# One block over prologue and both image pairs, and the key-value jobs' element-wise work one pass sooner

## Chip, cores and metric

The kernel runs on the eight cores of one Trainium2 chip. Each core works alone on its own four images; nothing is exchanged between cores. The time of a run is the device time of the slowest core, in microseconds (us). TensorE is called PE here, VectorE DVE, ScalarE ACT, GpSimd POOL; SP is the engine that issues the DMAs. All data are float32.

## What is computed

The reference is a depthwise 3x3 convolution with a residual, and then one block of a Fourier network with Galerkin attention:

```python
def _forward(x, ...):
    x = x + _afno(_ln(x, n1_g, n1_b), afno_w1, afno_b1, afno_w2, afno_b2)
    x = _ln(x, n2_g, n2_b)
    h = x.reshape(Bx, Hx * Wx, C)
    x = x + _galerkin(h, wq, bq, wk, bk, wv, bv, lnk_g, lnk_b, lnv_g, lnv_b, wo, bo).reshape(Bx, Hx, Wx, C)
    x = _ln(x, n3_g, n3_b)
    h = jax.nn.gelu(x @ w_up.T + b_up, approximate=False)
    x = x + h @ w_down.T + b_down
    return x
```

`x` is 32 images of 56x56 pixels with 64 channels. `_afno` takes a real 2-D Fourier transform, sends each frequency through a two-layer block MLP with a relu and a soft threshold, transforms back and adds its input. `_galerkin` normalizes keys and values per head over 8 channels, sums their outer products over all pixels, and applies the result to the queries.

## The kernel before

Two images fill the 128 partitions (2 x 64 channels) and are called a pair; a core has two pairs. The program is three blocks of five hand-written engine programs each. Every engine takes its instructions in the order written and waits on semaphores. A block ends when all engines have reached its end, and after each block stands one more barrier that also clears the semaphores:

```python
nc.all_engine_barrier(sems_to_clear=all_sems)
```

**The prologue** (L588 to L875) loads weights and the first pair's images, convolves them (PE L632, DVE L499), takes the first LayerNorm (LN1) and transforms the rows (PE L666, copies ACT L744 into `flat`). Behind that it folds weights: DVE L839 makes two small tensors from SBUF into SBUF (`w_sel` counts them), PE L688 to L695 multiplies, and DVE L872 to L875 copies the products (`kv_w` to `wq_g`).

**A pair's block** (L887 to L1618) then runs, with nearly all of it on PE in series:
1. 29 transposes of `flat` (PE L915, in eight groups, one PSUM bank each), copied by ACT (L1184, even groups) and DVE (L1342, odd groups); the column transform (PE L922), copied to `parts` (ACT L1192, DVE L1352). SP then moves four quarters of `parts` with four DMAs each (L903, semaphore `m_in`). DVE L1356 adds a constant to one column of `flat`.
2. The block MLP in eight steps, one for each quarter and image (PE L939 and L954, relu on ACT L1203 and DVE L1367, threshold DVE L1378).
3. The inverse transforms, and in one loop over t the second LayerNorm (LN2) and the start of the key-value work. For each group of 8 image rows: PE L1013 and L1023, DVE L1444 adds the residual, ACT L1270 squares, DVE L503 sums, ACT L509 takes the root, DVE L514 and L1455 normalize, PE L1062 transposes, ACT L1277 copies (`x3`).
4. 14 key-value jobs: PE L1033 multiplies into one of six PSUM banks, ACT L1244 squares and L1252 copies, DVE L1418 sums (`kv_sum`), ACT L1259 takes the root, DVE L1428 inverts (`kv_rstd`), POOL L1605 and L405 (or DVE L405 for the jobs in `VALUES_DVE`) make `khat` and `vhat`, and PE L1047 accumulates their product. ACT and DVE do the element-wise work of the first jobs within the loop of LN2, the rest in a loop behind it.
5. Mixing matrix, third LayerNorm, and the MLP in seven chunks (up PE L1119, gelu ACT L1325, down PE L1133, POOL L1615 residual, DVE L1532 output), stored by SP (L908).

In the first pair's block POOL also convolves part of the next pair's images (eight taps, each a product L1589 and a sum L1591), DVE the rest, and LN1 and the row transform of the next pair (PE L563, copies ACT L570) stand at the block's end. The next pair's images are loaded at the block's start (SP L895). After the last pair's block a last block holds only SP's wait for the stores (L1624).

## Time and profile before

| what | value |
|---|---|
| three runs | 369.59, 369.86 (median), 369.97 us |
| the profiled execution | 369.4 us |
| its span on the slowest core (core 0) | 367.6 us |
| spans of the eight cores | 364.6 to 367.6 us |
| PE busy | 337.7 us (92%), 2702 instructions |
| DVE busy | 241.1 us (66%) |
| ACT busy | 220.0 us (60%) |
| POOL busy | 91.1 us (25%) |

The span is the time from a core's first to its last instruction; around it the profiled execution spent another 1.8 us. A busy PE is not a PE at its peak: matmuls are pipelined, and the clock that the chip grants it can fall to half.

### The profile page before, as it was taken

The numbers are of one execution on the slowest core, as the hardware profiler recorded it, in microseconds if no ns is written. First come the engines' busy times: TensorE is split into PE (matmuls) and PEld (weight loads), VectorE is DVE, ScalarE is ACT, GpSimd is POOL, SyncE is SP. The second block draws the span as 40 slices with busy tenths as digits, with TensorE's granted clock in tenths as the row PEclk, the third lists the DMA queues.
The fourth block names the chain that finished last, engine by engine and source line by source line (L and its number), as shares of the span: only waits on it lengthen the run. The fifth ranks groups of instructions, "written<-read, shape, count | busy, mean of one in ns | idle before, by whom it ended". The sixth has DMA issues, their size and how long they took to land. (4 is left out here: it accounts for less than half of the span.)

```text
span 367.6 us, 7012 instructions; the slowest of 8 cores (364.6 to 367.6 us)
## 1 busy us (share of the span) xinstructions
PE 337.7 (92%) x2702; PEld 208.8 (57%) x2702; DVE 241.1 (66%) x444; ACT 220.0 (60%) x451; POOL 91.1 (25%) x103
## 2 busy tenths in 40 slices
PE   0999799999987998999989799999998899899995
PEld 0589772248755876434544694225865688343441
DVE  5967357876598958998545536886579995931211
ACT  1189247761469939657465536776057985785571
POOL 2420089991002831333300000000000670101000
PEclk9999899999999999999999989999999999999999
DMA  7700453000000000001010107000000000000111
GB/s 186 239 4 2 177 115 68 2 2 2 0 2 0 3 2 2 0 0 77 0 52 2 50 18 161 6 0 2 4 0 2 0 2 2 0 0 2 76 50 53
DMA packets 4897, 12.49 MB, mean 34 GB/s; under 512 B 896, under 2 KB 3712, under 8 KB 4608
## 3 DMA queue, kind: packets, MB, share of 16 engines
q1 hardware_dynamic: 4864, 12.04, 11.2%
q8 instruction: 22, 0.36, 0.4%
q14 instruction: 11, 0.09, 0.1%
HBM read 5.50 MB, written 3.21 MB: 24 GB/s over the span
## 5 line engine op out<-in xcount | busy, mean ns | idle before, releaser
L1325 ACT ACTIVATE big<-ps,up_b 128x448 f32<-128x448 f32 x112 | 61.1, 647 | 36.6 <-PE ps L1119 36.4
L1119 PE MATMUL ps<-u_sb,up_w 64*128 64x448 f32 x224 | 50.0, 559 | 2.5 <-ACT u_sb L1305 2.1
L1133 PE MATMUL ps<-big,kept_w 128*64 128x448 f32 x224 | 45.6, 546 | 0.0
L1367 DVE TENSOR_SCALAR big<-ps,kept_w 128x392 f32<-128x392 f32 (+1 forms) x64 | 37.9, 635 | 10.4 <-PE ps L939 9.7
L1203 ACT ACTIVATE big<-ps,kept_w 128x392 f32<-128x392 f32 (+1 forms) x64 | 34.8, 595 | 15.4 <-PE ps L939 13.8
L1615 POOL TENSOR_SCALAR ostage<-u_sb,second_w,y_b 128x448 f32<-128x448 f32 x14 | 18.8, 1344 | 80.7 <-DVE u_sb L1525 56.9
L1119 PEld LDWEIGHTS ps<-u_sb,up_w 64*128 64x128 f32 x224 | 21.1, 186 | 29.0 <-issue 18.5
L939 PE MATMUL ps<-parts,l_w 32*128 32x392 f32 (+1 forms) x256 | 33.4, 550 | 0.0
L1595 POOL MEMSET tk<- 112x8 f32 x14 | 1.6, 113 | 121.8 <-PE ps L1023 121.8
L499 DVE SCALAR_TENSOR_TENSOR x<-xin,first_w,x 128x440 f32<-128x440 f32 (+8 forms) x21 | 30.1, 1435 | 0.5
L1033 PE MATMUL ps<-kv_w,flat 128*112 128x256 f32 x112 | 28.7, 380 | 0.0
L954 PE MATMUL ps<-big,kept_w 128*32 128x392 f32 (+1 forms) x256 | 28.4, 516 | 0.0
L1133 PEld LDWEIGHTS ps<-big,kept_w 128*64 128x64 f32 x224 | 14.6, 136 | 22.3 <-issue 16.5
L1589 POOL TENSOR_SCALAR tap_p<-xin,first_w 128x880 f32<-128x880 f32 (+3 forms) x8 | 19.6, 2451 | 27.1 <-DMA xin<-in_x_dram 26.4
L939 PEld LDWEIGHTS ps<-parts,l_w 32*128 32x128 f32 x256 | 12.0, 183 | 20.3 <-ACT big L1203 15.7
L1605 POOL TENSOR_TENSOR khat<-big,kv_rstd 112x256 f32<-112x256 f32 x28 | 18.0, 647 | 19.2 <-DVE kv_rstd L1428 18.3
L1532 DVE TENSOR_TENSOR ostage<-ps,ostage 128x448 f32<-128x448 f32 x14 | 8.7, 621 | 19.7 <-PE ps L1133 19.4
L503 DVE TENSOR_REDUCE ln_sum<-sq 112x8 f32<-112x512 f32 x28 | 18.8, 677 | 3.1 <-ACT sq L726 2.5
L1525 DVE COPY u_sb<-ps 128x448 f32<-128x448 f32 x12 | 7.5, 622 | 18.8 <-PE ps L1091 18.8
L632 PE MATMUL ps<-xin,ostage 32*32 32x440 f32 (+1 forms) x288 | 11.3, 659 | 8.9 <-DMA xin<-in_x_dram 8.9
L1033 PEld LDWEIGHTS ps<-kv_w,flat 128*112 128x112 f32 x112 | 17.7, 176 | 2.9 <-ACT flat L1277 0.6
L1047 PE MATMUL ps<-khat,vhat 112*128 112x130 f32 x112 | 17.1, 277 | 2.3 <-DVE vhat L405 2.0
(155 smaller groups left out, 635.7 us busy)
## 6 DMA issues: line engine op xcount, KB each, us to landing
parts<-parts SPq DMA_DIRECT2D x24, 98.0 KB, 2.2
xin<-in_x_dram SPq DMA_DIRECT2D x1, 1568.0 KB, 6.9
big<-in_prep_dram SPq DMA_DIRECT2D x1, 1345.0 KB, 12.3
out_dram<-ostage SPq DMA_DIRECT2D x2, 672.0 KB, 3.2
xin<-in_x_dram SPq DMA_DIRECT2D x1, 896.0 KB, 7.1
parts<-parts SPq DMA_DIRECT2D x8, 112.0 KB, 2.3
out_dram<-ostage SPq DMA_DIRECT2D x2, 448.0 KB, 2.5
out_dram<-ostage SPq DMA_DIRECT2D x4, 224.0 KB, 2.0
```

The lines of the kernel that those rows point to most:

```text
L499: dve.scalar_tensor_tensor(to, src, tap_weight(i, row), before, ALU.mult, ALU.add).then_inc(conv_done, 1)
L503: dve.tensor_reduce(ln_sum[0:T2, g * 8:(g + 1) * 8], squares.rearrange("p (n c) -> p n c", c=C), AX_X, ALU.add)\
L939: pe.matmul(bank(job % 6, cols), l1_w[rows, sub * P:(sub + 1) * P], f_mov[rows, b, quarter(n)], start=True, stop=True).then_inc(l1_mm, 1)
L954: mm = pe.matmul(ps[32 * q:32 * q + 32, 6 + step % 2, 0:cols], wt["w_l2"][:, c * 32:(c + 1) * 32], f_hid[:, step % 2, j, 0:cols], start=(h ...
L1033: mm = pe.matmul(ps[0:T2, t % 6, s * 2 * P:(s + 1) * 2 * P], x3[:, at:at + T2], kv_w[:, :], start=True, stop=True)
L1119: pe.matmul(bank(banks[job], CH), up_w[rows, u * P:(u + 1) * P], u_sb[rows, c % U_SLOTS, :], start=True, stop=True).then_inc(up_mm, 1)
L1133: mm = pe.matmul(ps[b * C:(b + 1) * C, down_banks[c], 0:CH], wt["w_down"][:, u * C:(u + 1) * C], m_hid[:, c % 2, 2 * u + b, :], start=(u = ...
L1203: act.activation(f_hid[:, step % 2, c, 0:cols], bank(job % 6, cols), ACT.Relu, bias=wt["b_l1"][:, CHUNK_OF[c]:CHUNK_OF[c] + 1]).then_inc(r ...
L1325: act.activation(m_hid[:, c % 2, j, :], bank(banks[job], CH), ACT.Gelu, bias=up_b[:, j // 2:j // 2 + 1]).then_inc(gelu_out, 1)
L1367: dve.tensor_scalar(f_hid[:, step % 2, c, 0:cols], bank(job % 6, cols), wt["b_l1"][:, CHUNK_OF[c]:CHUNK_OF[c] + 1], 0.0, ALU.add, ALU.max)\
L1589: pool.tensor_scalar(product, src, tap_weight(t, rows[0]), None, ALU.mult).then_inc(tap_out, 1)
L1615: pool.tensor_scalar(ostage[:, c * CH:(c + 1) * CH], u_sb[:, c % U_SLOTS, :], col["n3_g"], y_b[:, :], ALU.mult, ALU.add).then_inc(res_out, 1)
```

## The change

All programs of an engine (prologue, first pair, second pair) stand behind each other in one block. The barriers between them are gone, one stands at the end, behind SP's wait for the stores. The semaphores are no longer cleared in between: some get a copy for each pair, the others count on. Where a barrier had stood, single waits take its place: the first transposes wait for the seven copies into `flat`, the group of the folded weights' bank waits for `fold_out`, the second pair's group in bank 1 for the last output of the first pair. The transposes go in the order `ZT_ORDER`. The second pair's images are loaded as soon as the first pair's convolution has read its own, and POOL's taps follow. The last quarter of the last down product of the first pair is issued behind the row transform. Each image's half of a quarter of `parts` has a semaphore of its own. Key-value products use seven PSUM banks in place of six. ACT and DVE take up the key-value jobs' work one pass sooner in the loop of LN2, DVE's inverses move into the loop too, and the values of job 0 go from DVE to POOL. The lines that only change their indentation or the count they wait for are left out.

```diff
+ZT_ORDER = (0, 2, 1, 3, 4, 5, 6, 7)
+KV_BANKS = (7, 0, 1, 2, 3, 4, 5)
-VALUES_DVE = tuple(range(0, KV_JOBS, 3)) + (KV_JOBS - 1,)
+VALUES_DVE = tuple(range(3, KV_JOBS, 3)) + (KV_JOBS - 1,)
...
-        nc.all_engine_barrier(sems_to_clear=all_sems)
...
+            def pair_sync(sp):
+                    sp.wait_ge(conv_mm, 1)
+                    sp.wait_ge(conv_done, len(DVE_ROWS) * len(TAPS))
                     sp.dma_start(xin[:, :], x[pair + 1, :, :]).then_inc(x_in, 16)
...
-                                sp.dma_start(*moved(b, ri, quarter(n))).then_inc(m_in[n], 16)
+                            sp.dma_start(*moved(b, ri, quarter(n))).then_inc(m_in[n][b], 16)
...
+            def pair_tensor(pe):
-                    for g, (first, n) in enumerate(KW_JOBS):
+                pe.wait_ge(spectrum_copied, NT // 4)
+                for g in ZT_ORDER:
+                    first, n = KW_JOBS[g]
+                    if pair > 0 and g == DOWN_BANKS[False][NCH - 1]:
+                        pe.wait_ge(o_out, groups_done)
+                    if pair == 0 and g == FOLD_BANK:
+                        pe.wait_ge(fold_out, 1)
...
-                        if b == 0 and sub == 0:
-                            pe.wait_ge(m_in[n], 64)
+                    if sub == 0:
+                        pe.wait_ge(m_in[n][b], 32 * (pair + 1))
...
-                        pe.wait_ge(x3_out, min(t + 1, NCH))
-                        if t >= 6:
-                            pe.wait_ge(kc_out, t - 5)
+                    held = KV_BANKS[t % len(KV_BANKS)]
+                    pe.wait_ge(x3_out, groups_done + max(t // 2 + 1, held + 1 if held < NCH else 0))
+                    if t >= len(KV_BANKS):
+                        pe.wait_ge(kc_out, jobs_done + t - len(KV_BANKS) + 1)
...
+                    if t == 0:
+                        pe.wait_ge(x3_out, groups_done + NCH)
...
-                    for u in range(UC):
+                for u in range(UC if final else UC - 1):
                         down(NCH - 1, u)
...
+                    down(NCH - 1, UC - 1)
...
+                    if t >= 6:
+                        kv_deviation(t - 6)
...
-                        if t >= 5:
-                            kv_square(t - 5)
-                            kv_copy(t - 5)
-                        if t >= 7:
-                            kv_deviation(t - 7)
+                    if t >= 4:
+                        kv_square(t - 4)
+                        kv_copy(t - 4)
...
-                        if t >= 7:
-                            kv_squares_sum(t - 7)
+                    if t >= 5:
+                        kv_squares_sum(t - 5)
+                    if t >= 6:
+                        kv_inverse(t - 6)
...
+                    pool.wait_ge(ln1_mm, LN1_BANKS.index(0))
...
-            nc.all_engine_barrier(sems_to_clear=all_sems)
+        nc.all_engine_barrier(sems_to_clear=all_sems)
```

PE's queue at the end of the prologue, before: the last folded products, the two ends of the block, and the first pair's transposes and column transform.

```order
L694 MATMUL ps<-big 128x128
L695 MATMUL ps<-big 128x128
L588 UNCONDITIONAL_BRANCH
L910 UNCONDITIONAL_BRANCH [waits barrier_Pool_Activation_PE_DVE_SP_release]
L915 MATMUL ps<-second_w,flat 112x128 x29
L922 MATMUL ps<-kept_w,tk 128x112 [waits zt_act]
```

The same place in the change, where the lines are numbered anew (L916 is the transpose, L925 the column transform).

```order
L589 MATMUL ps<-big 128x128
L590 MATMUL ps<-big 128x128
L916 MATMUL ps<-second_w,flat 112x128 [waits dw_out]
L916 MATMUL ps<-second_w,flat 112x128 x13
L916 MATMUL ps<-second_w,flat 112x128 [waits fold_out]
L916 MATMUL ps<-second_w,flat 112x128 x14
L925 MATMUL ps<-kept_w,tk 128x112 [waits zt_act_0,kept_in]
```

Both branches went, and the first 14 transposes now wait for the copies into `flat` alone, the others for the folded weights' copies too.

POOL's queue behind its last work on the weights (`kept_w`), before: the taps of the next pair stand behind the barrier.

```order
L614 TENSOR_TENSOR kept_w<-kept_w 128x128 x2
L588 UNCONDITIONAL_BRANCH
L878 ISA [waits barrier_Pool_Activation_PE_DVE_SP_gather]
L1578 UNCONDITIONAL_BRANCH
L1589 TENSOR_SCALAR tap_p<-xin,first_w 128x896 [waits x_in]
L1591 TENSOR_TENSOR x<-xin,tap_p 128x896 [waits tap_out]
```

And in the change (L1598 and L1600 are the taps' products and sums).

```order
L509 TENSOR_TENSOR kept_w<-kept_w 128x128 x2
L1598 TENSOR_SCALAR tap_p<-xin,first_w 128x896 [waits ln1_mm,x_in]
L1600 TENSOR_TENSOR x<-xin,tap_p 128x896 [waits next_tap]
L1598 TENSOR_SCALAR tap_p<-xin,first_w 128x16x55 [waits next_pool]
L1600 TENSOR_TENSOR x<-x,tap_p 128x16x55 [waits next_tap]
```

The taps moved into the prologue; what starts them is the arrival of the next images and three products of LN1.

DVE's queue in the loop of LN2, before, from the normalization (L1455) of the fifth group to that of the seventh and last, and on to the first inverse of a key-value job (L1428; L1418 sums for such a job).

```order
L1455 TENSOR_TENSOR tk<-ps,ln_rstd 112x8x63 [waits ln2_rstd]
L503 TENSOR_REDUCE ln_sum<-sq 112x8 [waits ln2_sq]
L514 RECIPROCAL ln_rstd<-ln_std 112x8 [waits ln2_std]
L1455 TENSOR_TENSOR tk<-ps,ln_rstd 112x8x63 [waits ln2_rstd]
L1418 TENSOR_REDUCE kv_sum<-big 112x64 [waits kv_sqd]
L514 RECIPROCAL ln_rstd<-ln_std 112x8 [waits ln2_std]
L1455 TENSOR_TENSOR tk<-ps,ln_rstd 112x8x63 [waits ln2_rstd]
L1418 TENSOR_REDUCE kv_sum<-big 112x64 [waits kv_sqd]
L1428 RECIPROCAL kv_rstd<-kv_std 112x64 [waits kv_stdd]
```

The same stretch in the change, up to the last normalization (L1462 normalizes, L1425 sums and L1435 inverts for a key-value job).

```order
L1462 TENSOR_TENSOR tk<-ps,ln_rstd 112x8x63 [waits ln2_rstd]
L1425 TENSOR_REDUCE kv_sum<-big 112x64 [waits kv_sqd]
L1435 RECIPROCAL kv_rstd<-kv_std 112x64 [waits kv_stdd]
L460 TENSOR_REDUCE ln_sum<-sq 112x8 [waits ln2_sq]
L471 RECIPROCAL ln_rstd<-ln_std 112x8 [waits ln2_std]
L1462 TENSOR_TENSOR tk<-ps,ln_rstd 112x8x63 [waits ln2_rstd]
L1425 TENSOR_REDUCE kv_sum<-big 112x64 [waits kv_stdd,kv_sqd]
L1435 RECIPROCAL kv_rstd<-kv_std 112x64 [waits kv_stdd]
L471 RECIPROCAL ln_rstd<-ln_std 112x8 [waits ln2_std]
L1462 TENSOR_TENSOR tk<-ps,ln_rstd 112x8x63 [waits ln2_rstd]
```

Between the fifth group's normalization and the last stand two sums and two inverses of key-value jobs, where one sum stood; one more sum, of job 0, moved ahead of the fifth.

## Rows read from the trace of the kernel before

**Rows 1.** The page's part 2: granted TensorE clock in 40 slices.
```profile
PEclk9999899999999999999999989999999999999999
```

**Rows 2.** Spans and mean granted clock of three of the cores.
```profile
core 0: 367.6 us, clock 0.991
core 2: 365.4 us, clock 1.000
core 5: 367.3 us, clock 0.993
```

**Rows 3.** Timeline of core 0, first barrier: start, us, engine, line, tiles [idle before <-releaser].
```profile
17.75 3.43 PE L632 MATMUL ps<-xin,ostage 32*32 32x440 f32 x96
...
34.21 0.48 DVE L839 TENSOR_SCALAR big<-big,kvb_col 128x128 f32<-128x128 f32 x2
...
35.48 0.61 PE L688 MATMUL ps<-big 128*128 128x256 f32 x2
...
38.43 0.34 DVE L875 SCALAR_TENSOR_TENSOR wq_g<-big,qb,ps 128x128 f32<-128x128 f32 x1
...
40.02 5.02 PE L915 MATMUL ps<-second_w,flat 128*112 128x128 f32 x29 [2.37 <-PEq L878]
```

**Rows 4.** One window of core 0: us, PE busy (x), PEclk, DMA share, GB/s.
```profile
41.00:42.00 1.00, 1.00 (x7) 0.50 1.14 263
```

**Rows 5.** Timeline of PE on core 2, the same stretch.
```profile
40.21 3.35 PE L915 MATMUL ps<-second_w,flat 128*112 128x128 f32 x29 [2.37 <-PEq L878]
...
50.51 2.81 PE L939 MATMUL ps<-parts,l_w 32*128 32x392 f32 x16 [0.49 <-DMA parts<-parts]
```

**Rows 6.** Timeline of core 0 at the end of the first pair.
```profile
198.26 4.73 PE L1133 MATMUL ps<-big,kept_w 128*64 128x448 f32 x24
...
202.92 6.51 PE L563 MATMUL ps<-second_w,tk 112*128 112x116 f32 x56
...
209.47 0.65 ACT L570 ACTIVATE flat<-ps,second_w 128x464 f32<-128x464 f32 x1 [0.24 <-PE ps L563]
211.36 5.00 PE L915 MATMUL ps<-second_w,flat 128*112 128x128 f32 x29 [1.93 <-PEq L1621]
```

**Rows 7.** Timeline of core 1: POOL's taps and DVE L1356.
```profile
51.52 2.07 POOL L1591 TENSOR_TENSOR x<-xin,tap_p 128x896 f32<-128x896 f32 x1
52.56 1.08 DVE L1356 TENSOR_SCALAR flat<-flat,dc_b 128x56 f32<-128x56 f32 x1
```

**Rows 8.** Timeline of core 0: the same, and the second pair's L1356.
```profile
51.76 2.49 POOL L1589 TENSOR_SCALAR tap_p<-xin,first_w 128x880 f32<-128x880 f32 x1
52.08 0.71 DVE L1356 TENSOR_SCALAR flat<-flat,dc_b 128x56 f32<-128x56 f32 x1
...
223.41 0.24 DVE L1356 TENSOR_SCALAR flat<-flat,dc_b 128x56 f32<-128x56 f32 x1
```

**Rows 9.** DMA issues: tiles, queue, count, KB each, median us to landing.
```profile
xin<-in_x_dram SPq DMA_DIRECT2D x1, 1568.0 KB, 6.9
```

**Rows 10.** Waits of PE from 94 to 150 us: total us, times, longest.
```profile
PE ps L1047 <- DVE vhat L405: 1.0, 1, 1.0
```

**Rows 11.** Timeline of core 0, LN2 and first key-value jobs.
```profile
108.67 0.70 DVE L1444 TENSOR_TENSOR ps<-ps,c 112x512 f32<-112x512 f32 x1 [0.31 <-PE ps L1023]
...
111.09 0.69 DVE L503 TENSOR_REDUCE ln_sum<-sq 112x8 f32<-112x512 f32 x1 [0.31 <-ACT sq L1270]
...
115.54 0.49 PEld L1033 LDWEIGHTS ps<-kv_w,flat 128*112 128x112 f32 x3 [0.30 <-ACT flat L1277]
...
117.36 0.65 POOL L1605 TENSOR_TENSOR khat<-big,kv_rstd 112x256 f32<-112x256 f32 x1 [1.01 <-DVE kv_rstd L1428]
117.44 0.67 DVE L1418 TENSOR_REDUCE kv_sum<-big 112x64 f32<-112x512 f32 x1
...
119.03 0.54 DVE L1428 RECIPROCAL kv_rstd<-kv_std 112x64 f32<-112x64 f32 x1
```

**Rows 12.** Timeline of core 0: the last DVE instruction.
```profile
363.69 0.62 DVE L1532 TENSOR_TENSOR ostage<-ps,ostage 128x448 f32<-128x448 f32 x1 [2.38 <-PE ps L1133]
```

More of the change, by code:

```diff
@@ L392, in frequencies @@
                     bank(g, n * T2).rearrange("p (k r h) -> p k r h", r=2, h=H))
-        def wait_values(eng, t):
-            on_dve = sum(job <= t for job in VALUES_DVE)
-            if t in VALUES_DVE:
-                eng.wait_ge(v_dve, on_dve)
-            else:
-                eng.wait_ge(v_pool, t + 1 - on_dve)
         def norm_values(eng, t, done):
@@ L586, in conv_place, with first_sync @@
             return parts[:, r * CH:(r + 1) * CH]
+        def first_sync(sp):
+            sp.dma_start(group_sb["first"][:, :], groups["first"]).then_inc(first_in, 16)
+            for row, n, arrived in X_PARTS:
+                at = slice(row * W, (row + n) * W)
+                sp.dma_start(xin[:, at], x[0, :, at]).then_inc(arrived, 16)
+            sp.dma_start(group_sb["second"][:, :], groups["second"]).then_inc(second_in, 16)
+            sp.dma_start(group_sb["prep"][:, :], groups["prep"]).then_inc(prep_in, 16)
+            sp.dma_start(group_sb["kept"][:, :], groups["kept"]).then_inc(kept_in, 16)
@@ L588, in build @@
+        programs = [pair_programs(pair) for pair in range(PAIRS)]
+        all_sems = range(sems[0].num, sems[-1].num + 1)
+        assert len(all_sems) == len(sems)
         with nc.Block() as block:
@@ L590, in _ @@
             def _(sp):
[L591 to L597 removed]
+                first_sync(sp)
@@ new lines, in _ @@
+                for pair_sync, _, _, _, _ in programs:
+                    pair_sync(sp)
+                sp.wait_ge(stored, 16 * PAIRS * len(STORES))
+            @block.tensor
+            def _(pe):
+                first_tensor(pe)
+                for _, pair_tensor, _, _, _ in programs:
+                    pair_tensor(pe)
+            @block.scalar
+            def _(act):
+                first_scalar(act)
+                for _, _, pair_scalar, _, _ in programs:
+                    pair_scalar(act)
```

1855 lines of the change are left out of this document (927 added, 928 removed).

## The prediction

> **What bounds the kernel now.** I first read the page's slices and the spans by core, then the timeline where the slices show something, and last the waits around it. The row of the granted clock has two dents, at about a ninth and at 57% of the span [rows 1]. Both lie where a barrier stands. In the timeline of core 0 PE finds its first transpose only 2.37 us after its last folded product [rows 3], and 1.93 us after the last row transform of the first pair [rows 6]. Behind the first of these gaps the granted clock is 0.50, which is the level of 1.2 GHz of the two (1.2 and 2.4) [rows 4]: the 29 transposes take 5.02 us. On core 2, after a gap just as long, they take 3.35 us [rows 5]; its mean clock is 1.000 and its span 2.2 us shorter than that of core 0 [rows 2]. So a barrier costs its gap on every core, and on some cores 1.67 us more for the slow transposes, and the slowest cores set the time. Core 0 pays the latter twice (5.02 and 5.00 us); for core 5, with a mean clock between those of cores 0 and 2, I assume once. Elsewhere PE is busy nearly throughout; within a pair it waits about 1 us for the first `vhat` [rows 10].
>
> **First barrier.** It goes, and with it core 0's gap of 2.37 us: the transposes need the copies into `flat`, which ACT ends before PE is through with the folded products. The group that waits for `fold_out` is fifth in the new order; 14 of 29 transposes at full clock last 3.35 x 14/29 = 1.6 us, from about 37.7 (40.02 - 2.37) to 39.3, and DVE's last fold copy ends at 38.77 [rows 3]. So that wait is covered by 0.5 us. Without the gap I expect no half clock: minus 2.4 and minus 1.7.
>
> **POOL's taps in the prologue.** This is the part that speaks against the change. The next pair's load waits for the convolution, whose last product on PE ends at 21.18 [rows 3], and lands 6.9 us later [rows 9]; in SP's queue it stands behind nothing but the loads of the weights. POOL then starts at 28.1 and alternates products of 2.5 us and sums of 2.1 us [rows 7, 8]: product to 30.6, sum to 32.8, product to 35.4, sum to 37.5. Before, POOL was idle here. Of DVE's rows in this stretch I look at L839, a scalar operation from SBUF to SBUF like L1356. On core 1 an L1356 that began beside POOL's sum lasted 1.08 us and ended at 53.64, 0.05 us after that sum [rows 7]; the one beside an idle POOL took 0.24 us; and on core 0 one took 0.71 beside a product, and ended before it [rows 8]. L839 runs twice from 34.21 to 34.69, and PE takes L688, which needs both, at 35.48 [rows 3]: a slack of 0.8 us. Below, the two lose nothing. Above, the first waits for the product's end at 35.4 and the second for the next sum's at 37.5; then `w_sel` is 2.9 us late and PE waits 2.1, about as long as the gap that had the slow clock behind it, so 1.7 more, together 3.8. The nearest row is core 0's, where L1356 lost 0.47 beside a product: so I let the first pass within the product and the second at its end, near 35.7 on core 0, and later by up to 1.6 on cores whose load lands later. I take plus 1.0 and keep 0 to 3.8.
>
> The Trainium skill ("SBUF — State Buffer", Who interferes with whom) says that a DVE instruction in a mode that uses both ports and a GpSimd instruction exclude each other for a whole instruction. Core 1's row agrees (0.05 us after the end), core 0's does not, as it ended 1.5 us before its product. By this rule the sum would take the upper price, which is the second rival below.
>
> **Second barrier.** Between the last row transform and the transposes PE had 1.93 us idle. ACT's last copy is still needed: it ends at 210.12, and PE's last transform ended at 209.43 (211.36 - 1.93) [rows 6], so 0.7 us remain. The moved quarter of the down product, 4 of 24 rows of 4.73 us or 0.8 us, now lies in just this time. That leaves minus 1.2. Ahead of the transform it leaves a hole, but there PE would wait for DVE's norm; I count nothing (minus 0.8 at best). The last output now follows the moved quarter on DVE, 0.62 us, while PE has two groups of transposes (8 of 29, 0.9 us) before the bank that it frees: covered by 0.3. And 5.00 us of transposes become 3.35: minus 1.65.
>
> **Halved waits for `parts`.** On core 2 PE waited 0.49 us for the four DMAs of the first quarter [rows 5], on core 0 not at all. With two to wait for this goes: minus 0.5 on core 2, nothing on core 0.
>
> **Key-value work.** With job 0 sooner, PE should not wait for its `vhat` (1.0) nor for the last `x3` before the seventh product (0.30) [rows 10, 11]. But DVE now does two sums of 0.67 and two inverses of 0.54 more ahead of the last normalization: 2.4 us, of which 0.31 and 0.31 fit into waits that DVE had there [rows 11], and some 0.1 for each is overlap with its neighbour. So the last `x3` comes some 1.1 us later and PE waits there instead: it blocks the last transposes and the key-value products queued behind them, and the first accumulation, which now waits for the last `x3`. ACT's extra job in this loop fits into its waits. Net 1.3 - 1.1, and a little in the tail: minus 0.3 for each pair. Bounds: minus 1.3 (the normalization is not late) to plus 1.1 (the waits remain).
>
> **End.** The last DVE instruction ends at 364.31 [rows 12], and two barriers passed while SP's last store landed, with a third behind it. Now two come after the landing. What two cost is seen at the first: from 38.77, DVE's end, to 40.02, 1.25 us [rows 3]. One more is plus 0.6 (0 to 1.25).
>
> **Sum.** On core 0: 367.6 - 2.4 - 1.7 + 1.0 - 1.2 - 1.65 - 0.6 + 0.6 = 361.65. On core 2, which has no slow clock to lose: 365.4 - 2.4 + 1.0 - 0.5 - 1.2 - 0.6 + 0.6 = 362.3. On core 5, with one: 367.3 - 2.4 - 1.7 + 1.0 - 1.2 - 0.6 + 0.6 = 363.0. The slowest has 363.0. The profiled execution took 1.8 us more than its span (369.4 to 367.6), so 364.8; it stood 0.46 below the median of the runs. As the cores' landings vary I round down: 364.6.
>
> **Rivals.** *DVE never waits for POOL*: without the 1.0, 363.6. For it: core 0's L1356 got through a running product; against: core 1's.
>
> *Both L839 wait whole instructions and the clock halves*: 364.6 - 1.0 + 3.8 = 367.4. For it: rows 7; against: the second may slip into the pause between two instructions of POOL.
>
> *The first transposes do not start before the folded weights are copied* (another engine's copy is late), and a gap of about 1 us stays at both places: 364.6 + 2 = 366.6. Against: the covers of 0.5 and 0.3 us above.
>
> *The normalization is late by the whole 2.4 in both pairs*: plus 1.1 each, 366.8.
>
> *The change does not do what it says*: PE idles as long at the new waits, and the clock halves as before. Only the halved waits and the key-value work are left, which the end takes back: 369.4. Nothing in the rows speaks for it but that the waits are new.
>
> *Slower*: POOL's taps hold up not only L839 but every DVE row of LN1 from 28.1 on (four norms, three sums, four inverses). Eleven rows with half of a POOL instruction each, 1.15 us, are 12.7 us: 364.6 - 1.0 + 12.7 = 376.3. It decides once DVE loses 6 us there, so five or six of the rows. Against it: a sum of the key-value work that begins 0.08 us behind a product of POOL takes 0.67 us, no longer than the 0.69 of LN2's sum of as many elements beside an idle POOL [rows 11].
>
> **Chances.** Forecast 0.45; no wait 0.22; both waits 0.15; the gap that stays 0.08; late normalization 0.04; no effect 0.03; slower 0.03. Two runs of this kernel differ by up to 0.1%, and I call 0.2% (0.7 us) what can be told from no change. So faster 0.94, same 0.03, slower 0.03. The range goes from 362.5 (no wait, and the key-value gain at its best) to 367.5 (both waits); the forecast's own is 363.6 to 365.6.
>
> **What would show it.** In the profile after: granted clock 1.00 throughout; the transposes at about 3.35 us on all cores, the first within 1.5 us of the last folded product. L839 with a duration over 0.5 us, ending at the end of a tap, would show the new wait; L688 later than 35.5 its price. In LN2 the last transposes some 1 us later, the first accumulation at the same distance as before or 0.3 us less. I am wrong if L839 stays at 0.48 us, if a clock of 0.50 shows up at another place, or if the end grows by more than 1.3 us.

## The result, and the profile after

| | time, us | ratio to the kernel before (95% interval) |
|---|---|---|
| before | 369.86 | |
| after | 366.23 (365.17, 366.17, 366.23, 366.45) | 0.990 (0.988 to 0.9919) |
| forecast | 364.6 (362.5 to 367.5) | |

A fifth run of the change, 414.73 us, is left out, as are such runs of the kernels below: the cores of one die had a clock far below the others in them.

The change gains 3.6 us of the 5.3 that were forecast. The profiled execution took 365.17, with a slowest span of 363.4 us. In the other three the slowest core took 364.4 to 364.6 us, at a mean granted clock of 0.986, 0.987 and 0.993, while cores at 0.998 or more ended at 360.1 to 362.8. So some cores still have half clock somewhere, and the slowest is one of them. The page's row of the granted clock (of core 6, the slowest), which answers to [rows 1], has lost its dents at the barriers and has a new one at three quarters of the span (the last slice is the idle end):

```profile
PEclk9999999999999999999999999999998999999998
```

The spans and mean clocks of four cores, as in [rows 2]:

```profile
core 0: 363.3 us, clock 0.991
...
core 2: 362.9 us, clock 0.998
...
core 5: 361.3 us, clock 0.999
core 6: 363.4 us, clock 0.991
```

The timeline of core 0 at the first barrier's place, which answers to [rows 3] (L561 is the row transform, L732 what was L839, L583 to L590 the folded products, L916 the transposes, L768 DVE's last fold copy; start, duration, instruction):

```profile
32.06 4.88 PEld L561 LDWEIGHTS ps<-second_w,tk 112*128 112x128 f32 x43 [0.25 <-issue]
...
35.23 2.48 POOL L1598 TENSOR_SCALAR tap_p<-xin,first_w 128x880 f32<-128x880 f32 x1
35.35 1.14 DVE L732 TENSOR_SCALAR big<-big,kvb_col 128x128 f32<-128x128 f32 x2
36.95 0.61 PE L583 MATMUL ps<-big 128*128 128x256 f32 x2
38.73 0.39 PE L590 MATMUL ps<-big 128*128 128x128 f32 x2
38.96 2.24 PE L916 MATMUL ps<-second_w,flat 128*112 128x128 f32 x19
39.90 0.33 DVE L768 SCALAR_TENSOR_TENSOR wq_g<-big,qb,ps 128x128 f32<-128x128 f32 x1
```

The transposes follow the last product without a gap and at full clock, and DVE's copies lie beside them. At the pair boundary of core 0 it is the same, with the moved quarter of the down product (L1139) ahead of the transposes, against [rows 6]:

```profile
199.41 6.48 PE L873 MATMUL ps<-second_w,tk 112*128 112x116 f32 x56 [0.63 <-DVE tk L861]
205.82 0.97 PE L1139 MATMUL ps<-big,kept_w 128*64 128x448 f32 x4
206.72 3.38 PE L916 MATMUL ps<-second_w,flat 128*112 128x128 f32 x29
```

The new dent lies in LN2 of the second pair. The timeline of PE there on core 0 (L1068 are the transposes of a group, L1037 a key-value product), and then the windows of the same stretch (start and end, length, busy time of PE, PEld, DVE, ACT and POOL, the granted clock, DMA):

```profile
275.82 0.60 PE L1068 MATMUL ps<-second_w,tk 112*128 112x112 f32 x4 [1.14 <-DVE tk L1462]
276.26 1.03 PE L1037 MATMUL ps<-kv_w,flat 128*112 128x256 f32 x4
278.24 0.97 PE L1068 MATMUL ps<-second_w,tk 112*128 112x112 f32 x4 [0.95 <-DVE tk L1462]
279.00 1.92 PE L1037 MATMUL ps<-kv_w,flat 128*112 128x256 f32 x4
```

```profile
276.00:278.00 2.00, 1.29 (x8) 0.79 (x7) 1.97 (x5) 1.82 (x6) 1.10 (x2) 1.00 0.00 0
278.40:281.60 3.20, 3.20 (x13) 2.65 (x13) 2.81 (x6) 1.75 (x5) 1.16 (x2) 0.50 0.00 0
```

PE waits twice for the normalization, and at the end of the second wait its clock falls to 0.50 (1.2 GHz): the next product takes 1.92 in place of 1.03 us. DVE is never idle in this part of the loop. Its timeline in the first pair shows why the normalization is late (L1425 is the sum of key-value job 0, L1462 the normalizations of groups 3 and 4):

```profile
104.66 0.68 DVE L1462 TENSOR_TENSOR tk<-ps,ln_rstd 112x504 f32<-112x504 f32 x1
105.26 0.67 DVE L1425 TENSOR_REDUCE kv_sum<-big 112x64 f32<-112x512 f32 x1
...
107.27 0.68 DVE L1462 TENSOR_TENSOR tk<-ps,ln_rstd 112x504 f32<-112x504 f32 x1
```

All eight cores have these waits in both pairs, but only four of the sixteen stretches have half clock: cores 1 and 7 in the first pair, 0 and 6 in the second.

A third loss is in layer 1 of the block MLP on cores 2 and 6. The timeline of core 6 (L1600 is POOL's sum of a tap, L1363 what was L1356, L942 and L957 the MLP's products):

```profile
47.91 2.05 POOL L1600 TENSOR_TENSOR x<-x,tap_p 128x880 f32<-128x880 f32 x1
48.55 1.47 DVE L1363 TENSOR_SCALAR flat<-flat,dc_b 128x56 f32<-128x56 f32 x1
50.60 0.92 PE L942 MATMUL ps<-parts,l_w 32*128 32x392 f32 x2 [0.19 <-DVE big L1374]
51.45 0.86 PE L957 MATMUL ps<-big,kept_w 128*32 128x392 f32 x8
```

L1363 ends at 50.02, 0.06 after the sum, in place of 0.24 us after its start. The relu behind it is late, and L957 starts 3.55 us after the first L942 (47.90), on core 0 2.54 (51.22 - 48.68).

The end of core 0, by the instructions of SP's wait (L1636) and of the barrier (L1668), with count, duration in ns (lowest, median, highest) and start:

```profile
L1636 SPq COMPARE_BRANCH  x1: 33/33/33, 361.8 to 361.8; - x1
```

```profile
L1668 POOLq EVENT_SEMAPHORE_RANGE_CLEAR  x1: 763/763/763, 362.4 to 362.4; - x1
```

The last store lands at 361.8 and the span ends at 363.3: a whole barrier with its clearing of the semaphores stands behind the landing. From the landing to the end of the span it takes 1.53 us on every core, in the kernel before 0.39. The clearing itself was shorter before (two barriers of L1621), as 99 semaphores were cleared and not 133; in both it is 5.7 ns for each:

```profile
L1621 POOLq EVENT_SEMAPHORE_RANGE_CLEAR  x2: 566/566/566, 210.6 to 365.3; - x2
```

The distances between the starts of PE's groups, before and after, give the account of the three cores on which the forecast's sum was made. "Start" is up to the first row transform of the prologue (29.16 and 30.31 on core 0), the next row from there to the first folded product (6.32 and 6.64), and so on.

| us | forecast | core 0 | core 2 | core 5 |
|---|---|---|---|---|
| start (landing of the images) | 0 | +1.15 | +0.13 | -0.24 |
| to the folded products (`w_sel`) | +1.0 | +0.32 | +0.61 | 0.00 |
| first gap | -2.4 | -2.53 | -2.47 | -2.53 |
| first transposes' clock (cores 0, 5) | -1.7 | -1.70 | -0.02 | -1.69 |
| waits for `parts` (core 2) | -0.5 | 0.00 | -0.56 | -0.32 |
| block MLP, first pair | 0 | -0.25 | +0.80 | +0.33 |
| LN2 to mixing, first pair | -0.3 | -0.47 | -0.50 | -0.48 |
| second gap | -1.2 | -1.16 | -1.20 | -1.20 |
| second transposes' clock (core 0) | -1.65 | -1.62 | +0.03 | +0.02 |
| LN2 to mixing, second pair | -0.3 | +0.59 | -0.48 | -0.47 |
| end | +0.6 | +1.39 | +1.23 | +0.63 |
| the rest | 0 | +0.02 | -0.05 | -0.03 |
| sum | -5.95, -3.1, -4.3 | -4.26 | -2.48 | -5.98 |

### The profile page after: what moved, and what is told of

It is laid out like the page before. It is cut to its first block, busy times and chain, and to the rows that moved or that the text cites. A ratio compares the mean times of both kernels' runs of the same rounds, so it can differ in the third digit from the quotient of the medians.

```text
span 363.4 us, 6963 instructions; the slowest of 8 cores (360.5 to 363.4 us)
## 1 busy us (share of the span) xinstructions
PE 335.6 (92%) x2702; PEld 206.7 (57%) x2702; DVE 241.8 (67%) x442; ACT 220.2 (61%) x451; POOL 90.9 (25%) x105
## 4 chain that ended last, share of the span: by engine, by line
PE 76%; DVE 12%; ACT 5%; issue 2%; DMA 2%; SPq 0%; DVEq 0%
PE ps L1125 10%; PE ps L1139 10%; PE ps L942 8%; PE ps L957 7%; PE ps L1037 5%; PE ps L1053 4%; PE ps L925 4%; PE ps L1004 3%; PE ps L527 3%; PE ps L1016 3%; PE ps L1044 2%; DMA xin<-in_x_dram 2%; PE ps L1026 2%; DVE tk L1462 2%; PE ps L873 2%
## 5 line engine op out<-in xcount | busy, mean ns | idle before, releaser
L1139 PE MATMUL ps<-big,kept_w 128*64 128x448 f32 x224 | 45.9, 547 | 0.0
L942 PE MATMUL ps<-parts,l_w 32*128 32x392 f32 (+1 forms) x256 | 33.9, 550 | 0.2 <-DVE big L1374 0.2
L1037 PE MATMUL ps<-kv_w,flat 128*112 128x256 f32 x112 | 29.6, 390 | 0.0
L957 PE MATMUL ps<-big,kept_w 128*32 128x392 f32 (+1 forms) x256 | 28.4, 516 | 0.0
L1139 PEld LDWEIGHTS ps<-big,kept_w 128*64 128x64 f32 x224 | 14.6, 136 | 22.0 <-issue 16.0
L942 PEld LDWEIGHTS ps<-parts,l_w 32*128 32x128 f32 x256 | 12.0, 183 | 21.1 <-ACT big L1209 10.4
L1598 POOL TENSOR_SCALAR tap_p<-xin,first_w 128x880 f32<-128x880 f32 (+3 forms) x8 | 19.7, 2458 | 10.4 <-DMA xin<-in_x_dram 9.7
L1037 PEld LDWEIGHTS ps<-kv_w,flat 128*112 128x112 f32 x112 | 18.6, 184 | 2.7
L1425 DVE TENSOR_REDUCE kv_sum<-big 112x64 f32<-112x512 f32 x28 | 18.4, 656 | 1.9 <-ACT big L1250 1.9
```

The source lines that it names most:

```text
L942: pe.matmul(bank(job % 6, cols), l1_w[rows, sub * P:(sub + 1) * P], f_mov[rows, b, quarter(n)], start=True, stop=True).then_inc(l1_mm, 1)
L957: mm = pe.matmul(ps[32 * q:32 * q + 32, 6 + step % 2, 0:cols], wt["w_l2"][:, c * 32:(c + 1) * 32], f_hid[:, step % 2, j, 0:cols], start=(h ...
L1037: mm = pe.matmul(ps[0:T2, held, s * 2 * P:(s + 1) * 2 * P], x3[:, at:at + T2], kv_w[:, :], start=True, stop=True)
L1139: mm = pe.matmul(ps[b * C:(b + 1) * C, down_banks[c], 0:CH], wt["w_down"][:, u * C:(u + 1) * C], m_hid[:, c % 2, 2 * u + b, :], start=(u = ...
L1598: pool.tensor_scalar(product, src, tap_weight(t, rows[0]), None, ALU.mult).then_inc(next_tap, 1)
```

## Experiments

All ratios are to the kernel before, run beside it on the same chip (e1 to e4 on one chip, e5 to e8 on another, e9 to e12 on a third). A dent is a stretch of time in which a core's granted clock is 0.50. Dents are counted in the profiled execution, where each kernel has 16 stretches of LN2 (eight cores, two pairs).

**e1, the key-value part undone.**

```diff
-KV_BANKS = (7, 0, 1, 2, 3, 4, 5)
-VALUES_DVE = tuple(range(3, KV_JOBS, 3)) + (KV_JOBS - 1,)
+KV_BANKS = (0, 1, 2, 3, 4, 5)
+VALUES_DVE = tuple(range(0, KV_JOBS, 3)) + (KV_JOBS - 1,)
...
-                    if t >= 5:
-                        kv_squares_sum(t - 5)
-                    if t >= 6:
-                        kv_inverse(t - 6)
+                    if t >= 7:
+                        kv_squares_sum(t - 7)
```

> The changed kernel with its key-value part undone: banks, values and the order of the element-wise work are those of before, the barriers stay away. Theory: the two sums and two inverses that DVE does sooner make PE wait 1.14 us for a normalization in LN2, and behind that wait the granted clock falls to 0.50 for 3.4 us on some cores, in one pair or the other, by chance; the slowest of eight cores has nearly always one or two of these. Then here the wait of 1.14 is absent in both pairs, no core shows 0.50 in LN2, PE waits about 1.0 us for the first vhat again, and each pair takes 0.48 us longer than in an undisturbed core of the changed kernel from the first key-value product to the mixing products. The slowest core loses one or two halved stretches (about 1.1 us each) and pays 0.95: 365.0 us, range 364.3 to 366.2. Rival A, the half clock in LN2 comes from something else (no barriers in between, another phase of the clock): 0.50 still shows there, and the time is 0.5 to 1.0 us above the changed kernel, 367.0. Rival B, the part is worth nothing either way: 366.2.

Measured: 365.75 us, 0.9894 (0.9869 to 0.9918), no different from the change's 0.990. The time lies between the theory's 365.0 and rival B's 366.2. PE on core 0:

```profile
107.39 0.60 PE L1068 MATMUL ps<-second_w,tk 112*128 112x112 f32 x4 [0.95 <-DVE tk L1462]
...
109.22 0.60 PE L1068 MATMUL ps<-second_w,tk 112*128 112x112 f32 x4 [0.36 <-DVE tk L1462]
...
110.75 0.60 PE L1068 MATMUL ps<-second_w,tk 112*128 112x112 f32 x4
...
114.24 0.69 PE L1053 MATMUL ps<-khat,vhat 112*128 112x130 f32 x4 [1.02 <-DVE vhat L389]
```

These are groups 4, 5 and 6; in the change their waits are 1.14, 0.95 and 0.36, and that for `vhat` is gone. No stretch of LN2 has half clock. A pair takes 31.0 us from the first key-value product to the mixing products (131.90 - 100.88), the change 30.5 where its clock holds (131.84 - 101.31). So 0.48 for each pair on undisturbed cores is a real gain, and the slowest core pays it back.

**e2, the key-value part alone.** The edit is that of the change, put into the kernel before.

> The kernel before with only the key-value part of the change: all barriers stay. Theory: PE's new wait of 1.14 us stands in LN2 here too, and some cores show 0.50 there besides the dents at the two barriers; undisturbed cores take 0.48 us less in each pair, disturbed ones 0.6 us more; the slowest core takes between 0.9 less and 0.6 more than before: 369.5 us, within 0.2% of before. Rival A, the drop in LN2 needs the missing barriers: no 0.50 between 90 and 130 us nor between 260 and 305 us, and 368.9 us. Rival B, my forecast of 0.3 us less in each pair: 369.3 us and a wait before the last transposes, not before those of the third group.

Measured: 369.97 us in the median of ten runs, 1.0001 (0.9987 to 1.0014). The waits of 1.14 and 0.95 stand in LN2 with all barriers in place, and one of 16 stretches (core 5, second pair) has 0.50. So the dent needs no missing barrier (rival A), and the part is worth nothing to the slowest core.

**e3, the end as before.**

```diff
-                sp.wait_ge(stored, 16 * PAIRS * len(STORES))
...
         nc.all_engine_barrier(sems_to_clear=all_sems)
+        with nc.Block() as block:
+            @block.sync
+            def _(sp):
+                sp.wait_ge(stored, 16 * PAIRS * len(STORES))
```

> The changed kernel with SP's wait for the stores in a block of its own behind the barrier that clears the semaphores, as before. Theory: of the end, 1.15 us are the barrier with its clearing of the semaphores that now follows the landing of the last store (361.8 to 363.3 us on the slowest core); here it passes while the store lands, so each core ends 0.35 us after the landing in place of 1.5, and the time is 1.15 us less: 365.1 us. Rival, the growth at the end is the landing itself, which took 1.8 to 3.1 us from its issue: the time stays at 366.2 us.

Measured: 365.22 us, 0.9894 (0.9855 to 0.9934). One of the six runs took 369.67 us, and with it the ratio can't be told from the change's; the trace can. From the end of DVE's last output to the end of the span it takes 3.32 us in the mean of the cores (3.06 to 3.68), in the change 4.46 (4.13 to 4.81), and from the landing to the end 0.39 on every core, in the change 1.53. The price of the barrier behind the landing is the 1.14 between them. The slowest core (core 1, 363.2 us) has its dent neither at a barrier nor in LN2 but at 51.8 us, in layer 1, where its L1363 had taken 1.47 us beside a tap.

**e4, POOL's taps start after L1363.**

```diff
                     pool.wait_ge(ln1_mm, LN1_BANKS.index(0))
+                    pool.wait_ge(zw_ready, 1)
```

> The changed kernel with one more wait: POOL's taps of the next pair start when DVE has added the constant to flat, at about 50 us in place of 28 to 33. Theory: DVE's operations from SBUF to SBUF wait for POOL, wholly beside a sum, in part beside a product. Without POOL beside them L732 takes 0.28 us and L1363 0.24 us on every core, PE takes the folded products 0.1 to 0.6 us sooner on cores 0 and 2, and no core loses the 0.8 to 1.0 us that cores 2 and 6 lost in layer 1: the slowest core gains 0 to 0.8 us, 365.8 us. POOL is through with its taps at about 88 us, just before LN2 asks for it. Rival A, the first layer on cores 2 and 6 is late for another reason (a transfer of parts): its loss stays, 366.2 us. Rival B, the taps, now ending later, hold up POOL's work in LN2: its memsets come late, 367 us or more.

Measured: 365.25 us, 0.9872 (0.9849 to 0.9894). L732 and L1363 on core 6 (duration in ns, lowest, median, highest):

```profile
L732 DVE TENSOR_SCALAR big<-big,kvb_col x2: 282/286/290, 34.3 to 34.5; 128x128 f32<-128x128 f32 x2
```

```profile
L1363 DVE TENSOR_SCALAR flat<-flat,dc_b x2: 244/244/245, 47.9 to 215.7; 128x56 f32<-128x56 f32 x2
```

On all eight cores the block MLP of the first pair now takes 40.65 us up to the inverse transform, which in the change were 40.6 to 41.7. On core 6 the last tap ends at 85.6, before LN2 asks for POOL at 91.7. The theory holds; 0.50 is still seen in 4 of 16 stretches of LN2.

**e5, the waits in LN2 filled with matmuls of no use, and e6, this with both repairs (e3, e4).**

```diff
                         g = t - 5
+                        if t in (7, 8):
+                            for _ in range({7: 8, 8: 6}[t]):
+                                pe.matmul(ps[:, t - 7, 4 * T2:BANK], wt["k_centre"][:, :], wt["w_down"][:, 0:BANK - 4 * T2],
+                                          start=True, stop=True)
                         pe.wait_ge(ln2_out, groups_done + g + 1)
```

> The changed kernel with matmuls of no use (eight and six of 128x64, written into an unused corner of a bank) on PE where it waits 1.14 and 0.95 us for the normalizations of groups 2 and 3 in LN2. Nothing else moves, so the product that waited starts when it did, or at most 0.1 us later. Theory: the clock in LN2 falls because PE is idle there. Then no core shows 0.50 between 95 and 125 us nor between 263 and 293 us, every core takes 30.5 us from the first key-value product to the mixing products in both pairs, and the slowest core loses only what other dents are left: 365.2 us, about 1 us less than the changed kernel. Rival, the clock falls for another reason than these waits: 2 to 4 of 16 stretches still show 0.50, and the time is 366.2 us or, if the filling delays PE, up to 367.

> Three repairs together: SP's wait behind the barrier (worth 1.14 us by the run before), the taps after the constant (no stall in layer 1 on any core), and the filled waits in LN2. Theory: the three act at different places and add up: the undisturbed core takes 361.1 (a core of the run with late taps) less 1.14, so 360.0 us, plus or minus 0.7 for the landing of the images; the slowest of eight has perhaps one dent left, in the last MLP of the first pair: 361 to 362 in span, 363.2 us in time. Rival, what one repair gains another dent takes back, since the slowest core is always one with a dent: 365 us.

Measured: 369.63 us, 0.9978 (0.9958 to 0.9997), and 366.61 us, 0.9906 (0.9885 to 0.9927). The experiment failed: the waits belong to groups 4 and 5, in passes 9 and 10, not to 2 and 3. PE of e5, core 0 (L1067 are the added matmuls):

```profile
101.44 1.90 PE L1067 MATMUL ps<-kept_w,second_w 128*128 128x64 f32 x16
...
105.28 1.45 PE L1067 MATMUL ps<-kept_w,second_w 128*128 128x64 f32 x12
...
111.01 0.60 PE L1072 MATMUL ps<-second_w,tk 112*128 112x112 f32 x4 [1.77 <-DVE tk L1466]
```

The filling stood where PE had work, held up the products that DVE needed, and made one wait of 1.77 out of the two. Half clock followed in 1 of 16 stretches in e5 and in 5 of 16 in e6. It shows the cost of filling in the wrong place, 2.2 us a pair (32.7 - 30.5 on core 1), and says nothing against the theory. In e5 the slowest core (core 5, 367.4 us) again has a dent in layer 1, at 52.3 us, behind 1.46 us of the operation that is L1363 in the change.

**e7, both repairs and the key-value part undone.** The edits are those of e1, e3 and e4.

> The first two of these repairs, and the key-value part undone in place of the filled waits. Theory: each core pays 0.48 us for each pair and has no dent in LN2, so 361.0 us for the undisturbed core and 362 for the slowest: 363.8 us, some 0.6 us above the run with filled waits. Rival, the early key-value work is worth its dents: 0.5 us above the sum of the two repairs, so 364.8.

Measured: 364.78 us, 0.9848 (0.9823 to 0.9873). No dent in LN2; but two cores have one at 31.3 us, in the prologue's row transform, and are the slowest (362.9 and 362.4; the others 359.3 to 361.6). What precedes that one I have not found. The time is the rival's 364.8, but these two cores set it, and the mechanism of the rival is not shown by it.

**e8, the first transposes wait for the folds.**

```diff
-                    if pair == 0 and g == FOLD_BANK:
+                    if pair == 0 and g == ZT_ORDER[0]:
                         pe.wait_ge(fold_out, 1)
```

> The changed kernel with the first of the first pair's transposes waiting for the copies of the folded weights, as all of them did behind the barrier, and no barrier. PE then idles from 38.7 until shortly after DVE's last copy at 40.2, about 1.5 us where before it idled 2.37. Theory: PE's idle time, not the barrier, is what the clock falls behind: 0.50 at the transposes on 2 to 5 of 8 cores, 3.33 us of transposes there becoming 5.0, and 1.5 us more on all: 368.5 us, range 367.6 to 369.4. Rival, the half clock belonged to the barrier: no core shows it there, and 367.7 us.

Measured: 366.62 us, 0.9917 (0.9886 to 0.9947). PE on core 0:

```profile
39.25 3.35 PE L916 MATMUL ps<-second_w,flat 128*112 128x128 f32 x29 [1.26 <-DVE wq_g L768]
```

The same wait stands on all eight cores, and none has half clock behind it in the profiled execution. So my expectation missed: a single idle 1.26 us there did not do it, as 2.37 us did on five cores in the kernel before (and on five in e2). Eight cores are few: if it came one time in five, none of eight would still come 17 times in 100 (0.8 to the 8th). The other traces say that no barrier is needed and that the length matters: 6 of 32 behind the single 1.77 us of e5 and e6, 7 of 16 behind the 1.93 us of the second barrier (before and e2), 10 of 16 behind the 2.37 us of the first. Whether the barrier adds something is not shown.

**e9, both repairs alone.** The edits are those of e3 and e4.

> The changed kernel with two repairs alone: SP's wait behind the barrier, and the taps after the constant. Theory: 1.14 us at the end and the stall in layer 1 add up on each core; the dents in LN2 remain on some cores. Undisturbed cores 359.3 to 360.5, the slowest with one or two dents 362 to 363: 364.3 us in time, 1.8 less than the changed kernel. Rival, the slowest core is set by dents alone, so the two together give no more than one of them: 365.2 us.

Measured: 364.15 us, 0.9852 (0.9826 to 0.9878). Both repairs hold on every core: 40.65 us for the block MLP of the first pair, and 0.39 us from the landing to the end. Three of 16 stretches have half clock, on cores 0, 5 and 6, and the slowest two are among these (cores 0 and 6, 361.4 and 361.3 us; core 2, without a dent, takes 359.3). Against e7, which differs by the key-value part alone, the ratio is the same (0.9848 there).

**e10, both repairs, and the waits filled in the right place.**

```diff
                         g = t - 5
+                        if t in (9, 10):
+                            pe.wait_ge(x3_out, groups_done + t - 6)
+                        for _ in range({9: 4, 10: 3}.get(t, 0)):
+                            pe.matmul(ps[:, t - 7, 4 * T2:BANK], wt["k_centre"][:, :], wt["w_down"][:, 0:BANK - 4 * T2],
+                                      start=True, stop=True)
```

> The two repairs, and matmuls of no use in LN2, this time where the waits are: four of 0.235 us ahead of the transposes of group 4 (the wait of 1.14 us) and three ahead of group 5 (0.95 us). Theory: the clock falls behind PE's idle time. The waits shrink to 0.2 and 0.25 us, each pair takes 30.5 us from the first key-value product to the mixing products as on an undisturbed core, and no core shows 0.50 in LN2: 0.5 to 1 us less than the two repairs alone, 363.5 us. Rival, the clock falls there for another reason: 0.50 on 2 to 4 of 16 stretches as before, and 364.3 us or, if the filling delays the transposes, 364.8.

Measured: 362.7 us in the median of four runs (361.45 to 363.8), 0.9812 (0.9784 to 0.9841). PE on core 2 (L1068 are now the added matmuls, L1073 the transposes):

```profile
105.77 1.00 PE L1068 MATMUL ps<-kept_w,second_w 128*128 128x64 f32 x8
107.08 0.60 PE L1073 MATMUL ps<-second_w,tk 112*128 112x112 f32 x4 [0.30 <-DVE tk L1467]
...
108.38 0.78 PE L1068 MATMUL ps<-kept_w,second_w 128*128 128x64 f32 x6
109.50 0.60 PE L1073 MATMUL ps<-second_w,tk 112*128 112x112 f32 x4 [0.34 <-DVE tk L1467]
```

No stretch of 16 has half clock, all take 30.5 us, and seven cores end within 0.5 us of each other (358.5 to 359.0). The eighth has a dent at 157 us, in the MLP. The transposes start no sooner than without the filling, so what is gained is the clock alone.

**e11, both repairs, and PE's order in LN2 changed.**

```diff
+                    if t >= 9:
+                        kv(t - 6)
                     if t >= 5:
                         g = t - 5
...
-                    if t >= 6:
+                    if 6 <= t < 9:
                         kv(t - 6)
```

> The two repairs, and in LN2's last three passes PE takes the key-value product of the pass ahead of the transposes, not behind them. The same instructions, one moved in each pass. Theory: the product of job 3 (0.87 us) lies in the wait of 1.14 us, which shrinks to 0.3; the wait ahead of group 5 grows to 1.1, that ahead of group 6 to 0.5; the first accumulation comes 0.5 us sooner, as its inputs are ready by then. So 0.5 us less on undisturbed cores in each pair (30.0 us from the first key-value product to the mixing products), and a dent in at most as many stretches as without it: 363.4 us. Rival, the transposes of groups 4 to 6 come later as they stand behind a product, DVE's and ACT's chain with them, and nothing is won: 364.3 us or more.

Measured: 362.35 us, 0.9813 (0.9786 to 0.984). PE on core 2 (L1070 are the transposes):

```profile
107.30 0.60 PE L1070 MATMUL ps<-second_w,tk 112*128 112x112 f32 x4 [0.28 <-DVE tk L1464]
...
109.71 0.60 PE L1070 MATMUL ps<-second_w,tk 112*128 112x112 f32 x4 [0.95 <-DVE tk L1464]
```

The waits before groups 4, 5 and 6 are 0.28, 0.95 and 0.36 us, and no stretch of 16 has half clock. The first accumulation comes 12.25 us after the first key-value product, 0.86 sooner than in e9 (13.11), but the mixing products come at 30.5 as before: in the tail PE waits for `vhat` again, 0.22 and 0.16 us, and goes at the pace of the engines that feed it. So the expected 0.5 us are not there, and the gain is again the clock. These two are the best versions run, 1.9% below the kernel before. Dents are not all gone: one of the six runs took 364.82 us, with three cores at a mean clock of 0.990 to 0.994, and where these had them is not known.

**e12, both repairs, and one wait for both images' `parts`.**

```diff
-                        pe.wait_ge(m_in[n][b], 32 * (pair + 1))
+                        for at in (0, 1) if b == 0 else ():
+                            pe.wait_ge(m_in[n][at], 32 * (pair + 1))
```

> The two repairs (end, taps), and the split of the waits for parts undone: the first image's product of a quarter waits for both images' transfers, as before. In the changed kernel 6.56 us lie between the first product of the column transform and the first product of the block MLP on all eight cores in both pairs, before it was 6.56 to 7.40 in the first pair. Theory: the split does that, since PE no longer waits for the second image's two transfers. Then here the distance is 6.6 to 7.4 again on most cores, with waits of 0.1 to 0.5 us for DMA in front of the first product, and the time is 0 to 0.5 us above that of the two repairs alone, 364.4 us. Rival, the distance got shorter through the new order of the transposes or the missing barrier: 6.56 on all cores, and 364.15 us.

Measured: 363.59 us, 0.9821 (0.9793 to 0.9849). In the first pair the distance is 6.56 to 7.16 us; PE on core 2:

```profile
48.36 2.16 PE L943 MATMUL ps<-parts,l_w 32*128 32x392 f32 x13 [0.53 <-issue]
```

So the split does take the waits away. The time is not above that of e9: half a microsecond on some cores is less than what dents change from run to run.

## Why the prediction was right, and where not

**The number.** 366.23 us lies in the range, but above the forecast's own 363.6 to 365.6. Of the signs that I had named for being wrong, two came: a clock of 0.50 at another place, and an end that grew by more than 1.3 us (1.39 on core 0). The rival whose number is nearest, 366.6 with a gap that stays, has the wrong mechanism, as there is no gap. I had also noted that the profiled execution stood 0.46 us below the median of the runs, and then rounded down instead of adding it; after the change it stands 1.06 below.

**The barriers.** Right in mechanism and size: -2.5 and -1.2 us of gap, and -1.7 and -1.6 on the cores that had half clock behind it. The covers held: no transposes wait for DVE's folds or for the last output. The waits for `parts` went on core 2 as forecast (-0.56), and on core 5 too (-0.32), which its sum had left out.

**POOL beside DVE's `w_sel`.** L732 does wait for POOL, but the term of 1.0 us was too large: PE is late for it by 0.6 us on core 2 and at most 0.1 on the others. The taps began at 28.2 to 31.3 us by core, with the landing of the images (forecast 28.1), and that decided what L732 met. The 0.32 us of core 0 are not this: there L732 ends at 36.49, 0.46 ahead of L583, while on cores 2 and 6 L583 follows it by 0.10; the time goes earlier, in the row transform (the 0.25 of L561 above, whose cause the profile does not show), and e9, whose taps come later, has the same 0.33 on its core 0. L732 took up to 1.79 in place of 0.48 us, but the slack covered it elsewhere. The 1.79 are on core 2, where the first of the two began beside a sum:

```profile
33.94 2.09 POOL L1600 TENSOR_TENSOR x<-xin,tap_p 128x896 f32<-128x896 f32 x1
34.52 1.79 DVE L732 TENSOR_SCALAR big<-big,kvb_col 128x128 f32<-128x128 f32 x2
```

What failed is the reading of [rows 8]: I took the 0.71 us beside a product for an operation that got through slowly. It was blocked for the first part of the product and then ran (below). The Trainium skill ("SBUF — State Buffer", Who interferes with whom) has a DVE instruction in a mode that uses both ports and a GpSimd instruction exclude each other for a whole instruction; for POOL's sums the trace agrees (1.47 us on core 6, to 0.06 after the sum), for its products it does not.

**What I left out.** The same taps met L1356 (now L1363) already in the kernel before [rows 7], and there I used its rows only as a price for L839. With the taps earlier it meets another phase of POOL: +0.8 and +1.0 us on cores 2 and 6, which were among the slowest. The run with late taps shows it. On one core each of e3 and e5, their slowest, half clock followed as well.

**Key-value work.** The wait was foreseen in kind and size: the last transposes come 1.07 us later (10.94 us after the first key-value product, 9.87 with the old order), forecast 1.1. In part this is luck, as the terms that I gave for it make 1.4 (2.42 - 0.62 - 0.4). The gain where the clock holds is 0.48, forecast 0.3. The step that failed is "PE waits there instead": I priced the wait as idle time, and did not ask what the clock does behind it, though the same page's dents had taught me just that for the barriers. I also looked at the new wait alone. PE waited in front of groups 4 and 5 already in the kernel before (core 0):

```profile
110.83 0.60 PE L1062 MATMUL ps<-second_w,tk 112*128 112x112 f32 x4 [0.95 <-DVE tk L1455]
...
112.66 0.60 PE L1062 MATMUL ps<-second_w,tk 112*128 112x112 f32 x4 [0.36 <-DVE tk L1455]
```

The change puts 1.14 us in front of group 4, not of the last, and the 0.95 and 0.36 move to groups 5 and 6; so two long waits stand close together, and half clock follows. That costs 1.06 us on a core that has it (+0.59 against -0.47 on core 0). Of the seven kernels with the new order and unfilled waits (after, e2, e3, e4, e8, e9, e12) 20 of 112 stretches had it, of the three with the old order (before, e1, e7) none of 48. Filling both waits (e10) left none of 16, shortening the first to 0.28 (e11) none of 16. At 20 of 112, none of 16 would come by chance 4 times in 100, none of 32 twice in 1000. The mean clocks of all runs agree: in the profiled executions of e9 to e12 the cores with a dent have 0.995 or less and all others 0.999 or more, and over all runs 0.995 or less is found on 45 of 88 cores in e9 and e12 and on 7 of 80 in e10 and e11. So I call it shown that PE's idle time there is the cause; why it takes one stretch in five is open.

**The end.** +1.14 for the barrier, near my upper bound of 1.25, not 0.6. I had halved a price of two barriers, but a block's end alone takes 0.39 us (the span's end in e3 behind the landing), and the dear part is the clearing, 0.57 us before and 0.76 now, which does not halve. The rest of the growth on core 0 (1.39 - 1.14) is its last store's landing.

**The slowest of eight.** The sum of the slowest core, 363.0, met the profiled 363.4 only by luck, as errors of both signs met: it was core 5's, which took 361.3, and core 0, with 361.65 in the forecast, took 363.3. I treated half clock as a property of a core; it is a chance that each core takes anew at each wait (at the first barrier cores 0, 1, 3, 5 and 6 had it before, cores 0, 2, 3, 5 and 6 in e2), and the time is the worst of eight. That is why the key-value part, 0.5 us better in every undisturbed stretch, is worth nothing in e1 and e2. "Granted clock 1.00 throughout" was wrong, as I said it could be. What differs by less than some 0.3% between two of these kernels can't be told in their times; the traces decide it.

## What to carry to other kernels

Price a new wait on PE twice: as idle time, and, where it is long or stands close to another, as half clock behind it on some cores, since the slowest of eight finds the worst case; if the wait can't go, shorten it with work from behind it, or fill it. When a long job on POOL is moved, look up every DVE operation from SBUF to SBUF in its new stretch, not only the one on the path now. And keep the clearing of semaphores beside a transfer, never behind the last landing.

## What the hardware did that was not expected

**POOL blocks DVE in pieces.** Of L732, L1363 and their counterparts, 112 executions in seven kernels (before, after, e1, e2, e3, e5, e8) began while a tap ran. All 45 that began within a sum (a tensor-tensor operation of 2.1 us) ended 0.05 to 0.12 us after it. Of those within a product (a tensor-scalar operation of 2.5 us), all 14 that began in its first 0.7 us ended 1.03 to 1.13 us after its start; all 24 that began 0.88 to 1.45 us after its start took 0.24 to 0.29 us, as with POOL idle; all 27 that began 1.54 to 2.3 us after it ended 0.05 to 0.15 us after its end (the other two began in its last 0.1 us). So a product leaves DVE a free stretch in its middle. On core 1 of the change L732 falls into it, on core 7 (both executions 0.84 to 0.97 us) just behind it:

```profile
33.91 2.48 POOL L1598 TENSOR_SCALAR tap_p<-xin,first_w 128x880 f32<-128x880 f32 x1
34.78 0.48 DVE L732 TENSOR_SCALAR big<-big,kvb_col 128x128 f32<-128x128 f32 x2
```

```profile
32.98 2.48 POOL L1598 TENSOR_SCALAR tap_p<-xin,first_w 128x880 f32<-128x880 f32 x1
34.57 1.04 DVE L732 TENSOR_SCALAR big<-big,kvb_col 128x128 f32<-128x128 f32 x2
```

**No half clock behind a lone wait of 1 us.** At the start of the last MLP, PE waits for `u_sb` on every core, in both pairs and in all fourteen kernels, for 1.03 to 1.06 us (core 0 of the change):

```profile
139.93 1.77 PE L1125 MATMUL ps<-u_sb,up_w 64*128 64x448 f32 x8 [1.06 <-ACT u_sb L1311]
```

None of these 224 waits has half clock behind it. The 1.14 and 0.95 us that stand close together in LN2 had it in 20 of 112 stretches, the 1.93 and 2.37 us at the barriers in 17 of 32.

**Half clock also behind little idle time.** In e2, e4, e5, e10 and e12 one or two cores have a dent at 155 to 160 us, in the MLP of the first pair; the last wait ahead of it is 0.37 or 0.38 us in all seven cases (core 1 of e4):

```profile
153.75 1.02 PE L1125 MATMUL ps<-u_sb,up_w 64*128 64x448 f32 x2 [0.38 <-DVE ostage L1541]
...
155.23 4.92 PE L1139 MATMUL ps<-big,kept_w 128*64 128x448 f32 x16
```

With the 224 waits of 1 us without a dent this says that the length of the last wait alone does not decide it. What does stays open.
